# One-core gated transformer: GpSimd's scatters and gathers of the last expert layer spread over the expert rounds

### What is the reference?

```python
def _route(x2d, router_weight, e_bias):
    scores = jax.nn.sigmoid(x2d @ router_weight.T)
    sc = scores + e_bias[None, :]
    ...
    _, tidx = jax.lax.top_k(masked, K)          # 2 of 4 groups of experts, then 4 experts
    tw = jnp.take_along_axis(scores, tidx, axis=1)
    tw = tw / (jnp.sum(tw, axis=-1, keepdims=True) + 1e-20)
    return (tidx, tw * SCALE)
...
g = jnp.einsum('th,eih->tei', x, gate_w)
u = jnp.einsum('th,eih->tei', x, up_w)
h = jax.nn.silu(g) * u
yo = jnp.einsum('tei,ehi->teh', h, down_w)
combine = jnp.zeros((T, E), tw.dtype).at[jnp.arange(T)[:, None], tidx].add(tw)
routed = jnp.einsum('te,teh->th', combine, yo)
shared = _mlp(hidden_states.reshape(-1, H), sh_gate_w, sh_up_w, sh_down_w)
return (routed + shared).reshape(orig_shape)
```

### What was edited?

GpSimd waits for TensorE (`h_done`) ahead of each group of operations. Block 0's scatters go four to each of the eight shared hidden units; in each of the 48 rounds GpSimd issues three operations (two where 32 run out): scatters of block 1 in rounds 0 to 10, of block 2 in 11 to 21, of block 3 in 22 to 32, gathers of block 0 in 33 to 43, and the first 12 gathers of block 1 in 44 to 47. The other 84 gathers (20 of block 1, 32 each of blocks 2 and 3) follow the rounds. VectorE's `combine` of pairs 0 to 3 moves to rounds 37, 40, 43 and 45; pairs 4 to 6 stand in jobs 5 to 7, and pairs 7 to 15 behind job 7 (before, only pair 15). The store of block 0's output moves from load 38 to load 53, and that of block 1 behind the loop.

```diff
--- before.py
+++ after.py
@@ -1592,7 +1592,9 @@
         GOT0 = 64 * (B // NB)
         SCALED = 2 * PAIR_STEPS * (B // 2)
         PIECES_AT = {2: 0, 3: 9}
-        PAIR_AT = {20: 0, 21: 1, 23: 2, 25: 3, 33: 4, 34: 5, 36: 6, 38: 7, 43: 8, 44: 9, 46: 10, 47: 11}
+        PER_GROUP = 3
+        PACED = (("scatter", 1, 0), ("scatter", 2, 11), ("scatter", 3, 22), ("gather", 0, 33), ("gather", 1, 44))
+        PAIR_AT = {37: 0, 40: 1, 43: 2, 45: 3}
         turned = psum[:, 4, :].bitcast(F16)
 
         def place_of_job(j):
@@ -1663,54 +1665,60 @@
                         load(l)
                     if l >= LAG:
                         store(l - LAG)
-                    if l == 38:
+                    if l == 53:
                         finish(0)
-                    if l == 50:
-                        finish(1)
-                for b in range(2, RG):
+                for b in range(1, RG):
                     finish(b)
                 sp.wait_ge(stored, 16 * RG)
 
             @block.gpsimd
             def _(pool):
-                def scatter(b):
-                    pool.wait_ge(rows_ready, b + 1)
-                    pool.wait_ge(x_lo, 2 * (b + 1))
-                    for t in range(RT):
-                        for k in range(K1):
-                            pool.indirect_dma_start(
-                                routed[b], bass.IndirectOffsetOnAxis(ap=rows[:, b * RT + t, k:k + 1], axis=0),
-                                xhl[:, b, t, :, :].rearrange("p s d -> p (s d)"), None,
-                                bounds_check=ROWS - 1, oob_is_err=False).then_inc(sent[b], 16)
-
-                def gather(b):
-                    for u in range(YB):
-                        pool.wait_ge(y_sent[u], 16 * (b + 1) * GROUPS // YB)
-                    for t in range(RT):
+                def scatter(b, first, end):
+                    if first == 0:
+                        pool.wait_ge(rows_ready, b + 1)
+                        pool.wait_ge(x_lo, 2 * (b + 1))
+                    for j in range(first, end):
+                        t, k = j // K1, j % K1
+                        pool.indirect_dma_start(
+                            routed[b], bass.IndirectOffsetOnAxis(ap=rows[:, b * RT + t, k:k + 1], axis=0),
+                            xhl[:, b, t, :, :].rearrange("p s d -> p (s d)"), None,
+                            bounds_check=ROWS - 1, oob_is_err=False).then_inc(sent[b], 16)
+
+                def gather(b, first, end):
+                    if b == 0 and first == 0:
+                        pool.wait_ge(x_lo, 2 * RG)
+                        pool.wait_ge(lg_done, RG)
+                    if first == 0:
+                        for u in range(YB):
+                            pool.wait_ge(y_sent[u], 16 * (b + 1) * GROUPS // YB)
+                    for j in range(first, end):
+                        t, k = j // K1, j % K1
                         nt = b * RT + t
-                        if nt >= GB:
+                        if nt >= GB and k == 0:
                             pool.wait_ge(used, 2 * K1 * ((nt - GB) // 2 + 1))
-                        for k in range(K1):
-                            pool.indirect_dma_start(
-                                yb[:, nt % GB, k, :], None, eo[b],
-                                bass.IndirectOffsetOnAxis(ap=rows[:, nt, k:k + 1], axis=0)).then_inc(got[nt % GB], 16)
+                        pool.indirect_dma_start(
+                            yb[:, nt % GB, k, :], None, eo[b],
+                            bass.IndirectOffsetOnAxis(ap=rows[:, nt, k:k + 1], axis=0)).then_inc(got[nt % GB], 16)
 
                 for half in range(2):
                     t0 = half * QT
                     pool.wait_ge(x_hi, half + 1)
                     pool.tensor_tensor(xhl[:, 0, t0:t0 + QT, 1, :], xn[:, t0:t0 + QT, :], xhl[:, 0, t0:t0 + QT, 0, :],
                                        ALU.subtract).then_inc(x_lo, 1)
-                scatter(0)
-                scatter(1)
-                scatter(2)
-                pool.wait_ge(x_lo, 2 * RG)
-                pool.wait_ge(lg_done, RG)
-                gather(0)
-                scatter(3)
-                gather(1)
-                gather(2)
-                gather(3)
-
+                OPS = RT * K1
+                for q in range(U0):
+                    pool.wait_ge(h_done, H0 + q)
+                    scatter(0, q * 4, q * 4 + 4)
+                for r in range(NR):
+                    pool.wait_ge(h_done, H0 + U0 + r)
+                    for what, b, begin in PACED:
+                        first, end = (r - begin) * PER_GROUP, (r - begin + 1) * PER_GROUP
+                        if 0 <= first < OPS:
+                            what_of = scatter if what == "scatter" else gather
+                            what_of(b, first, min(end, OPS))
+                gather(1, 12, OPS)
+                gather(2, 0, OPS)
+                gather(3, 0, OPS)
             @block.tensor
             def _(pe):
                 mm = nc.tensor.matmul
@@ -2236,9 +2244,10 @@
                     products_of_job(j)
                     add_job(j - 1)
                     lowers_of_job(j)
-                    combine(7 + j)
+                    combine(j - 1)
                 add_job(7)
-                combine(15)
+                for pair in range(7, 16):
+                    combine(pair)
         stack.close()
 
     attention(0)
```

### What did one profiled run look like?

One profiled execution on the slowest core, in us unless ns is written; L12 is line 12 of the kernel. 1 busy time (PEld: TensorE's weight loads), 2 busy tenths in 40 slices (PEclk: granted clock), 3 DMA queues, 4 the chain that ended last, 5 costly groups with the idle time before them and its releaser, 6 DMA issues. The chain is left out here.

```text
span 1945.6 us, 42333 instructions
## 1 busy us (share of the span) xinstructions
PE 1611.9 (83%) x16024; PEld 1210.9 (62%) x16024; DVE 1181.0 (61%) x2641; ACT 922.3 (47%) x1607; POOL 759.2 (39%) x926
## 2 busy tenths in 40 slices
PE   4699999758999999999983899999954788777783
PEld 3356656447888888888872465666533477565551
DVE  4688787636455555555545887887623655644444
ACT  3478777634444444444431465566433255333330
POOL 2256567857100001010006544432213736576326
PEclk8799999968999999999996899999975899998996
DMA  9843333114644544553213444432205589999984
GB/s 285 209 115 72 65 60 77 42 37 151 222 132 163 192 153 147 173 185 103 64 44 100 95 93 77 90 59 59 42 14 194 148 180 233 220 259 270 211 207 127
DMA packets 394204, 261.08 MB, mean 134 GB/s; under 512 B 319135, under 2 KB 366667, under 8 KB 392728
## 3 DMA queue, kind: packets, MB, share of 16 engines
q1 hardware_dynamic: 367768, 173.06, 36.2%
q0 software_dynamic: 26240, 85.32, 14.6%
HBM read 77.81 MB, written 107.74 MB: 95 GB/s over the span
## 5 line engine op out<-in xcount | busy, mean ns | idle before, releaser
L1379 PE MATMUL ps<-m_xT,m_w_halves 128*128 128x256 f16 x3360 | 416.1, 274 | 5.2 <-DMA m_xT<-dispatched 3.1
L1379 PEld LDWEIGHTS ps<-m_xT,m_w_halves 128*128 128x128 f16 x3360 | 330.2, 98 | 45.6 <-DMA m_xT<-dispatched 3.4
L948 ACT ACTIVATE a_probs<-ps 128x1024 f32<-128x1024 f32 (+1 forms) x256 | 234.6, 916 | 175.3 <-PE ps L793 172.5
L1396 PE MATMUL ps<-m_w_halves,m_hiddenT 128*128 128x256 f16 x1680 | 229.4, 273 | 8.4 <-DVE m_hiddenT L1490 8.4
L1057 POOL TENSOR_TENSOR a_probs<-a_probs,a_half_above 128x512 f32<-128x512 f32 x128 | 162.0, 1269 | 154.8 <-ACT a_probs L948 154.3
L1357 POOL DMA_DIRECT2D expert_out<-m_y x40 | 28.7, 718 | 483.0 <-DVE m_y L1466 483.0
L1448 ACT ACTIVATE m_hiddenT<-m_hidden 128x256 f16<-128x256 f32 x280 | 116.6, 416 | 185.7 <-DVE m_hidden L1487 185.7
L1490 DVE TENSOR_TENSOR m_hiddenT<-m_hidden,m_hiddenT 128x256 f16<-128x256 f32 x280 | 119.1, 425 | 135.0 <-ACT m_hiddenT L1448 135.0
L1814 PE MATMUL ps<-m_w_halves,m_rowsT 128*128 x1152 | 152.6, 283 | 44.5 <-DMA m_rowsT<-routed 44.3
L1129 DVE TENSOR_REDUCE a_qT<-ps 128x4 f16<-128x1024 f32 x128 | 156.6, 1223 | 49.5 <-PE ps L804 48.5
L1396 PEld LDWEIGHTS ps<-m_w_halves,m_hiddenT 128*128 128x128 f16 x1680 | 162.5, 98 | 33.3 <-DVE m_hiddenT L1490 14.5
(11 more groups left out here) (272 smaller groups left out, 2816.6 us busy)
## 6 DMA issues: line engine op xcount, KB each, us to landing
routed<-m_zeros POOLq DMA_DIRECT2D x32, 768.0 KB, 4.2
routed_out<-m_y SPq DMA_DIRECT2D x48, 512.0 KB
r_w_load<-in_L_w SPq DMA_DIRECT2D x24, 896.0 KB, 8.0
dispatched<-r_xT SPq DMA_DIRECT2D x10, 1024.0 KB, 6.8
expert_out<-m_y POOLq DMA_DIRECT2D x40, 256.0 KB, 2.6
a_ctx_in<-in_ctx SPq DMA_DIRECT2D x32, 256.0 KB, 3.0
m_experts_load<-in_L_experts SPq DMA_DIRECT2D x18, 384.0 KB, 3.5
experts_f<-m_experts_halves SPq DMA_DIRECT2D x18, 384.0 KB, 2.8
```

Of the source, the lines that this page charges most:

```text
L948: A(pr[:, g % 2, 2 * jp:2 * jp + 2, :], SC[:, :, 0:SPAN], ACT.Exp, scale=1.0 / math.sqrt(DH)).then_inc(asem["ex"], 1)
L1379: last = mm(psum[:, v % HB, m * CH:(m + 1) * CH], wh[:, u, ws_, m, d_ * F0 + f_ * P:d_ * F0 + (f_ + 1) * P], xT[:, q % XB, xs_ * KT + d_, ...
L1396: last = mm(psum[:, 4 + 2 * (q % 2) + t, 0:D], hT[:, hs_, f_, t * P:(t + 1) * P], wh[:, u, ws_, 2, f_ * D:(f_ + 1) * D], start=f_ == 0 and ...
```

### What were the times without the change?

| | before |
|---|---|
| median of 3 runs | 1953.59 us |
| profiled execution, time / span | 1947.37 / 1945.6 us |
| granted TensorE clock, mean | 0.919 |
| TensorE matmul busy | 1611.9 us (83%) |
| VectorE busy | 1181.0 us (61%) |
| ScalarE busy | 922.3 us (47%) |
| GpSimd busy | 759.2 us (39%) |
| scatters, L1681 | 128, 132.6 us busy |
| gathers, L1694 | 128, 125.4 us busy |
| L1814 waiting for loads of routed rows | 44.3 us |

### Faster or slower?

The edit cost 3.5% of the run time.

The changed kernel takes 2020.21 us (median of 9 runs), before 1951.77 us (median of 10): the ratio is 1.0346, 95% interval 1.0323 to 1.0369, so about 68 us slower.

The account below looks back on a forecast made before the run. It took turned loads in SyncE's queue to bound the rounds and GpSimd's issue of gathers the end. End +67, rounds -22 and later first round +5 summed to +50: 2004 us, range 1980 to 2028.

Parts of the forecast that it names:

- The step that reads the end: Tail behind the rounds: 80 gathers at 1.29 us, 103 us instead of 41, +62; with the later start +67.
- the gain in the rounds: The 48 rounds: less GpSimd traffic and fewer VectorE adds were to save 22 us.
- 17 for less traffic: Rounds: 7.3 us with GpSimd issuing all the time against 6.6 mostly idle; half the difference over 48 rounds, 17 us.
- 5 for fewer adds: Rounds: fewer adds on VectorE were to save another 5 us.
- its four loads: Rounds: TensorE waits for four turned loads a round, 1.277 us each in SyncE's queue, 5.1 us.
- The later start: Ahead of the rounds: block 0's scatters, spread over the shared units, delay the first round by an estimated 5 us.
- The way in which the time might not have gone up: Rounds: the loads' 44.3 us wait and the adds' stalls vanish, saving about 75 us, for 1946 us; faster 0.03.

### Why was the prediction right in its direction and 16 us low?

The forecast was 2004 us, a sum of +67 for the end, -22 for the rounds and +5 for their start; measured are 2020.2 us and, in the traces, +66.1, -1.4 and +6.8. The stated range of 24 us to either side was wide enough to hold the miss in the rounds.

- **Main cause, shown from both sides: GpSimd's gathers issue one behind the other, and 80 instead of 32 of them are left when the rounds are over.** GpSimd gathers into a ring of buffers for four tiles, and VectorE frees them by adding two tiles, a pair, at a time. The gathers run at 1.26 us each, eight to a pair of tiles every 10.1 us, and the stretch from the last routed matmul to the end grows from 75.4 to 141.5 us. Of these 66.1 us, 60.6 are the longer run of gathers (100.6 against 40.0 us) and 5.5 their later start behind the last routed matmul (29.6 against 24.1 us). Moving only VectorE's adds late in the old kernel (and the output store that waits for them), with GpSimd's program untouched, made it 2006.2 us (138.6 us for that stretch). Bringing the gathers of blocks 0 to 2 back into the rounds of the new kernel, with its waits for TensorE kept, made it 1962.3 us (79.5 us).
- **The step that reads the end was right.** It took the rate of issue from 32 old gathers (40.0 us for 31 steps), counted those that the ring of four tiles lets through only after pair 4's adds, and placed that about 5 us after the old start. The trace has GpSimd idle for 25 us until just that add, and then 80 gathers in 100.6 us.
- **The step that failed is the gain in the rounds, forecast as 22 us (17 for less traffic, 5 for fewer adds) and measured as 1.4 us.** It compared one window of 30 us with GpSimd flooding (181 matmuls) with one where it was mostly idle (201), and took the difference for the price of GpSimd's traffic. But TensorE idled nearly alike in the two (7.2 and 6.9 us); what differed was the mean time of a matmul (126 and 115 ns), at a mean granted clock of 0.87 and 0.94 of 2.4 GHz (each window mixes the two levels, 1.2 and 2.4 GHz). The neighbouring window before, flooded just as much, contradicts the reading too (TensorE, its weight loads, VectorE, ScalarE, GpSimd: busy us and counts; then clock, DMA share, GB/s):

```profile
1710.00:1740.00 30.00, 22.82 (x209) 17.08 (x208) 15.69 (x29) 12.39 (x21) 22.99 (x24) 1.00 1.10 270
```

  209 matmuls at the same 22.99 us of GpSimd work, a higher DMA share, the same 7.2 us idle and a clock of 1.00. In the old kernel with only the adds late, GpSimd idled for 91 us of the rounds, and TensorE ran 209 and 197 matmuls in 30 us, against 213 and 180 in two windows with GpSimd issuing all the time; SyncE's queue took 6.65 us a round there, and 6.64 us while GpSimd was issuing all the time. So GpSimd's traffic did not set that queue's pace, and spreading it returned next to nothing. In the change TensorE's waits for loads within the rounds even rose, from 44.3 to 49.1 us, and it was busy 7.3 us longer at the lower mean clock (0.92 against 0.94); what lowered the clock was not tried. TensorE's waits for VectorE fell by 8.6 us and its other idle time by 4.9 us, which leaves the 1.4.
- **What holds the changed kernel's rounds is in good part SyncE's queue.** The prediction had its four loads (5.1 us a round) but left out the store and the loads that take longer than the median. Loads and stores follow each other with gaps of 0.04 us, 6.65 us a round even with GpSimd idle, and SyncE waited for TensorE or ScalarE only 15.6 us of the changed kernel's rounds (35.3 us of the old kernel's, where the queue was less tight). With the stores issued by ScalarE the rounds fell from 314.1 to 300.4 us, and the kernel from 2020.2 to 2008.5 us. That is half of the 30 us taken from the queue; what holds the other half stays open. The Trainium skill, "DMA: Bandwidth & Descriptors", section "Issuing engines are not separate DMA queues", says that starting DMAs from several engines saves only sequencer time, usually small beside the DMA itself. The trace agrees that the gain (13.7 us) is no more than the queue time taken away (30 us). A store's 0.58 us in the queue is also small beside the 4.0 us that the old kernel's last one took to land; but four loads and a store follow one behind the other, and SyncE waits for only 0.3 of a round's 6.5 us.
- **Fewer adds in the rounds were worth the 5 us forecast or somewhat more; pacing GpSimd was not worth the other 17.** TensorE's waits for VectorE in the rounds fell from 14.4 to 5.8 us in the change. With the adds late alone they fell to 8.8 us, and the old kernel's rounds took 309.3 instead of 315.5 us; that run also moves 48 gathers out of the rounds, so it does not part the two. With GpSimd's pacing as well, but block 0's scatters at once, they took 311.4 us, and in the full change 314.1 us.
- **The later start was sized right, +6.8 against 5 us.** Spreading block 0's scatters over the shared units delays the first routed load by 18.9 us, of which 6.8 us reach TensorE; the loads had been running ahead. Issuing those scatters at once gave 2012.2 us, about 8 us less, which is little more than the noise; its first routed matmul came 6.3 us earlier.
- **The way in which the time might not have gone up, all waits for loads gone, did not come:** the wait rose from 44.3 to 54.8 us. Its price, 1946 us, left out the 5 us for the later start; with them it is 1951 us.

### What carries over to other kernels?

When work is deferred behind a stage, count the operations left for the end, the rate at which one engine issues them and what frees their buffers: here 48 more gathers at 1.26 us explain 60 of 68 us. Look for that in the consumer's order too, since a ring of four buffers passes a late add on VectorE back to GpSimd at once. Before crediting a stage with relief from traffic, read the pace in several windows with and without that traffic, and look at the idle time and the granted clock before the count of matmuls. Where one queue issues back to back, try taking work out of it: here 48 stores fewer shortened the rounds by 13.7 us.

### What was unexpected of the hardware?

GpSimd's indirect DMAs cost the turned loads almost nothing here. In the old kernel with the adds late, a round of four loads and a store took 6.64 us of SyncE's queue with GpSimd issuing scatters or gathers for 23 of 30 us (DMA share 1.04 to 1.15), and 6.65 us with GpSimd idle (0.70). Taking the stores out of that queue did not shorten the loads in it: the 192 loads occupied it for 283.2 us, against 276.5 us with the stores among them.
